# Reordering TensorE's products inside one step of a fused graph-attention and message-passing kernel

## The edit

The same operations are issued, in another order within a step.

- TensorE: the message product stands behind the odd taps instead of ahead of them. The even taps run as one set of nine instead of five and four, the product W_HN (`ghn`) follows them, then the second flips, and then the distances. The pair taps run as five and four instead of three, two and four, and message passing stands behind the spreading instead of ahead of the pair taps.
- ScalarE: the copies of the second flips stand ahead of the exponential of the distances.
- VectorE: `odd_sums` stands ahead of the message bias, and `even_sums` behind the fourth row maximum.

```diff
@@ -611,11 +611,11 @@
                     high_qk(0, p)
                     high_qk(1, p)
                 exp(t, 2)
+                copy_probT(1)
                 if has(l):
                     groups(act, dist_full, l)
                     groups(act, AT_made, l - 1)
                     nc.scalar.activation(ps_dist, ps_dist, ACT.Exp, scale=2.0).then_inc(near_made, 1)
-                copy_probT(1)
                 exp(t, 3)
                 copy_probT(2)
                 if has(t):
@@ -837,18 +837,19 @@
                     low_qk(1, p)
                     row_max(t, 1)
                     denominator(t, 0)
+                    odd_sums()
                     if has(l):
                         groups(dve, msg_full, l)
                         groups(dve, nmp_full, l - 1)
                         V_.tensor_tensor(msg[:, :, :], ps_msg.rearrange("p (b n) -> p b n", b=G),
                                          msg_bias[:, :].unsqueeze(1).broadcast_to([P, G, P]), ALU.add
                                          ).then_inc(msg_added, 1)
-                    odd_sums()
                     add_edge(t, 2)
                     row_max(t, 2)
                     denominator(t, 1)
                     add_edge(t, 3)
                     row_max(t, 3)
+                    even_sums()
                     denominator(t, 2)
                 if has(l):
                     groups(dve, near_made, l)
@@ -861,7 +862,6 @@
                     count(dve, out_st[q], (t - 2 - q) * 8)
                     V_.tensor_tensor(out_t[:, q].rearrange("p b n -> p (b n)"), ps_outT,
                                      x2[:, q].rearrange("p b n -> p (b n)"), ALU.add).then_inc(out_made, 1)
-                even_sums()
                 denominator(t, 3)
                 if has(t + 2):
                     moments_1(t + 2, q)
@@ -1155,24 +1155,29 @@
                 if not opening:
                     project(0, p)
                     project(1, p)
-                if has(l):
-                    for b in range(G):
-                        sl = slice(b * P, (b + 1) * P)
-                        last = mm(ps_msg[:, sl], h2[:, 1 - q, sl], w_full[:, W_MSG, :], start=True, stop=True)
-                    last.then_inc(msg_full, 1)
                 if closing(t):
                     groups(pe, z_tanh_made, l - 1)
                     three(ps_ghn, W_HN, h2T, True, True).then_inc(ghn_full, 1)
                     groups(pe, r_tanh_made, l - 1)
                     three(ps_r, W_HR, h2T, True, False)
                 odd_taps()
+                if has(l):
+                    for b in range(G):
+                        sl = slice(b * P, (b + 1) * P)
+                        last = mm(ps_msg[:, sl], h2[:, 1 - q, sl], w_full[:, W_MSG, :], start=True, stop=True)
+                    last.then_inc(msg_full, 1)
                 scores(t, 2, q)
                 scores(t, 3, q)
                 flip(0)
                 if opening:
                     project(0, p)
                     project(1, p)
-                even_taps(0, 5)
+                even_taps(0, EVEN_TAPS)
+                if has(l) and not closing(t):
+                    groups(pe, edge_added, t, G)
+                    groups(pe, z_tanh_made, l - 1)
+                    three(ps_ghn, W_HN, h2T, True, True).then_inc(ghn_full, 1)
+                flip(1)
                 if has(l):
 
                     groups(pe, odd_taken, l)
@@ -1180,12 +1185,6 @@
                     for b in range(G):
                         last = mm(ps_dist[:, b * P:(b + 1) * P], U[:, b], V[:, b], start=True, stop=True)
                     last.then_inc(dist_full, 1)
-                flip(1)
-                even_taps(5, EVEN_TAPS)
-                if has(l) and not closing(t):
-                    groups(pe, edge_added, t, G)
-                    groups(pe, z_tanh_made, l - 1)
-                    three(ps_ghn, W_HN, h2T, True, True).then_inc(ghn_full, 1)
                 if has(t - 2):
                     groups(pe, oT_made, t - 2)
                     groups(pe, edge_added, t, G)
@@ -1194,13 +1193,7 @@
                 weigh(0)
                 weigh(1)
                 flip(2)
-                if has(l):
-                    groups(pe, AT_made, l)
-                    groups(pe, msg_made, l)
-                    for b in range(G):
-                        last = mm(ps_nmp[:, b * P:(b + 1) * P], msg[:, b], AT[:, b], start=True, stop=True)
-                    last.then_inc(nmp_full, 1)
-                pair_taps(0, 3)
+                pair_taps(0, 5)
                 flip(3)
                 if has(t):
                     groups(pe, rden_widened, t)
@@ -1210,7 +1203,12 @@
                             ps_spread[:, b * P:(b + 1) * P],
                             rden_wide[:, b * H:(b + 1) * H, :].rearrange("p h d -> p (h d)"), ident[:, :])
                     last.then_inc(spread_full, 1)
-                pair_taps(3, 5)
+                if has(l):
+                    groups(pe, AT_made, l)
+                    groups(pe, msg_made, l)
+                    for b in range(G):
+                        last = mm(ps_nmp[:, b * P:(b + 1) * P], msg[:, b], AT[:, b], start=True, stop=True)
+                    last.then_inc(nmp_full, 1)
                 weigh(2)
                 weigh(3)
                 if isinstance(t, int) and t == -1:
```

## What the kernel has to compute

```python
def reference(x, adj, ...):
    h = jnp.maximum(_layernorm(x), 0.0)
    x = x + _L0_gnn_ref(h, adj, adj, W_q, W_k, W_v, W_e, W_o)
    h = jnp.maximum(_layernorm(x), 0.0)
    x = x + _L1_gnn_ref(h, adj, ...)
    return x

# _L0_gnn_ref
scores = einsum('bhid,bhjd->bhij', q, k) / sqrt(HD) + einsum('bij,h->bhij', edge, W_e[:, 0])
scores = where(adj_mask[:, None], scores, -inf)
out = einsum('bhij,bhjd->bhid', softmax(scores), v)
return out.transpose(0, 2, 1, 3).reshape(b, n, D) @ W_o.T

# _L1_gnn_ref
h = relu(_bn(_conv1d(xc, conv1_w, 0), ...))
h = _bn(_conv1d(h, conv2_w, 8), ...)               # 17 taps
x_conv = transpose(relu(h + xc), (0, 2, 1))
s = x @ w_se.T + b_se
dist = sq[:, :, None] + sq[:, None, :] - 2.0 * einsum('bnd,bmd->bnm', s, s)
A = exp(-dist) * mask
msg = relu(x @ w_msg.T + b_msg)
x_nmp = einsum('bnm,bmd->bnd', A, msg)
gi, gh = concatenate([x_conv, x_nmp], -1) @ w_ih.T + b_ih, x @ w_hh.T + b_hh
r, z = sigmoid(gi_r + gh_r), sigmoid(gi_z + gh_z)
nn_ = tanh(gi_n + r * gh_n)
return (1.0 - z) * nn_ + z * x
```

## Where the time went without the edit

| what | value |
|---|---|
| median of three executions | 611.29 us (610.48 to 611.78) |
| the profiled execution: time, span | 615.35 us, 613.6 us |
| TensorE busy | 568.9 us, 93% of the span |
| ScalarE busy | 472.5 us, 77% |
| GpSimd busy | 452.7 us, 74% |
| VectorE busy | 427.9 us, 70% |
| chain of work that ended last | PE 85%, ACT 6%, DVE 3%, the rest 6% |
| largest groups on that chain | taps (L1056) 17%, flips (L1103) 9%, weigh (L1115) 5%, odd taps (L1066) 5% |

### Profiler output for the unedited kernel

The page is one execution under the profiler, slowest core; times in us unless marked ns, Lnnn a source line. Parts: engine busy times, 40 slices in busy tenths (PEclk is TensorE's granted clock), DMA queues, the critical chain, the costliest instruction groups (busy, mean ns, idle before and its releaser), DMA issues.

```text
span 613.6 us, 14920 instructions
## 1 busy us (share of the span) xinstructions
PE 568.9 (93%) x4922; PEld 510.4 (83%) x4922; DVE 427.9 (70%) x984; ACT 472.5 (77%) x1534; POOL 452.7 (74%) x322
## 2 busy tenths in 40 slices
PE   3486689999999999999999999999999999999994
PEld 2365588989989898989899898989899898989792
DVE  3582567868686877878686868778685868586524
ACT  2376396978789796979788896969797888969431
POOL 6938277887979797978879797979888797963140
PEclk9855699999999999999999999999999999999998
DMA  6919172654628192735537291827355371900000
GB/s 195 220 37 220 38 192 52 175 103 128 134 95 179 34 215 60 182 75 164 105 121 142 78 196 34 208 66 177 81 154 106 124 131 61 198 19 19 1 20 17
DMA packets 51532, 69.85 MB, mean 114 GB/s; under 512 B 4537, under 2 KB 38992, under 8 KB 47280
## 3 DMA queue, kind: packets, MB, share of 16 engines
q1 hardware_dynamic: 51504, 69.50, 46.9%
HBM read 48.32 MB, written 20.97 MB: 113 GB/s over the span
## 4 chain that ended last, share of the span: by engine, by line
PE 85%; ACT 6%; DVE 3%; SPq 2%; issue 2%; DMA 1%; POOL 0%; DVEq 0%; ACTq 0%
PE ps L1056 17%; PE ps_t L1103 9%; PE ps_s L1115 5%; PE ps L1066 5%; PE ps_s L1014 4%; PE ps_s L1261 3%; ACT prob L539 3%; PE ps_s L1228 3%; PE ps L1069 2%; PE ps_t L1027 2%; PE ps_s L982 2%; PE ps L1201 2%; PE ps L1161 2%; PE ps L1181 2%; PE ps_s L1123 2%; PE ps_s L1125 2%
## 5 line engine op out<-in xcount | busy, mean ns | idle before, releaser
L539 ACT ACTIVATE prob<-prob,minus_max 128x128 f32<-128x128 f32 x512 | 198.0, 393 | 47.7 <-DVE minus_max L782 47.7
L416 POOL TENSOR_TENSOR prob<-prob,neg 128x1024 f32<-128x1024 f32 x64 | 152.8, 2388 | 5.0
L412 POOL TENSOR_TENSOR prob<-adj_t,we 128x1024 f32<-128x1024 f32 x64 | 121.4, 1897 | 31.0 <-PE ps_t L1103 26.3
L539 ACT ACTIVATION_READ_ACCUMULATOR prob<-prob,minus_max 128x1 f32 x512 | 98.6, 192 | 0.0
L782 DVE TENSOR_REDUCE minus_max<-prob 128x8 f32<-128x1024 f32 x64 | 77.9, 1217 | 1.6
L1103 PE MATMUL ps_t<-ident,prob 128*128 128x128 f32 x512 | 71.6, 285 | 0.6 <-ACT probT L551 0.6
L551 ACT ACTIVATE probT<-ps_t 128x512 f32<-128x512 f32 x128 | 68.7, 590 | 0.9 <-PE ps_t L1103 0.5
L1103 PEld LDWEIGHTS ps_t<-ident,prob 128*128 128x128 f32 x512 | 58.4, 145 | 6.7 <-issue 3.6
L737 DVE TENSOR_TENSOR prob<-ps_s,prob 128x1024 f32<-128x1024 f32 x48 | 57.6, 1200 | 0.1
L469 POOL TENSOR_TENSOR rstd<-ve,minus_half 128x4 f32<-128x4 f32 x16 | 16.3, 1018 | 46.0 <-DVE ve L895 46.0
L789 DVE RECIPROCAL rden<-sums 128x8 f32<-128x8 f32 x64 | 12.7, 198 | 52.4 <-ACT prob L539 52.4
(11 more groups left out here) (200 smaller groups left out, 1680.8 us busy)
## 6 DMA issues: line engine op xcount, KB each, us to landing
Q<-qk_dram SPq DMA_DIRECT2D x64, 256.0 KB, 4.5
qk_dram<-q_split SPq DMA_DIRECT2D x16, 512.0 KB, 2.8
qk_dram<-k_split SPq DMA_DIRECT2D x16, 512.0 KB, 3.5
K<-qk_dram SPq DMA_DIRECT2D x32, 256.0 KB, 7.5
K<-qk_dram SPq DMA_DIRECT2D x64, 128.0 KB, 7.9
xt<-in_x_dram SPq DMA_DIRECT2D x16, 256.0 KB, 4.8
adj_t<-in_adj_dram SPq DMA_DIRECT2D x16, 256.0 KB, 2.7
xr<-in_x_dram SPq DMA_DIRECT2D x16, 256.0 KB, 2.8
```

Of the source, the lines that this page charges most:

```text
L412: gp.tensor_tensor(prob[:, b], adj_t[:, parity, b].unsqueeze(1).broadcast_to([P, H, P]), we[:, :].unsqueeze(2).broadcast_to([P, H, P]), AL ...
L416: gp.tensor_tensor(prob[:, b], prob[:, b], neg[:, b].unsqueeze(1).broadcast_to([P, H, P]), ALU.add).then_inc(edge_made, 1)
L539: last = nc.scalar.activation(prob[:, b, h], prob[:, b, h], ACT.Exp, bias=minus_max[:, b, h:h + 1], accum_out=sums[:, b, h:h + 1])
```

## Expected

TensorE was taken to bound the steady steps, ScalarE almost as closely. A gain of 0.09 us a step, about 1.4 us over 15 steps, gave 609.9 us, savings ahead of the spreading counted lost; predicted 609.8 us, range 605.8 to 612.2.

## On the chip

Slower: a run takes 0.85% more time than it did.

The changed kernel takes 617.91 us (median of six executions, 614.71 to 619.41) where the kernel before takes 611.60 us (six executions). The ratio is 1.0085 with a 95% interval of 1.0064 to 1.0105: it is slower by 5.2 us, between 3.9 and 6.4 us. The two medians lie 6.3 us apart; where this document says by how much a kernel is slower, it goes by the ratio. The prediction was 609.8 us with a range of 605.8 to 612.2 us.

The account below looks back on a forecast made before the run.

Parts of the forecast that it names:

- savings ahead of it are lost: Ahead of the spreading in steady steps: an estimated 0.2 to 0.4 us a step saved on TensorE becomes a wait for ScalarE.
- the sum behind the spreading: TensorE from the spreading on: six pair-tap matmuls leave (0.90 us), message passing comes in (0.81 us), gaining 0.09 us a step.
- new waits were unlikely: In the steady step: moving message passing and the message product was thought unlikely to bring new waits; no size given.
- the message bias still ends ahead of the even taps: VectorE's message bias would still be finished before TensorE's even taps start, so no new wait there; no size given.
- the loop: Period-setting chain: spreading along TensorE to the last gate products, where ScalarE had waited 1.40 us, then ScalarE to the next widening.
- message passing is needed only by the gates several us later: Behind the spreading: message passing's result would be read only by the gates, so its later place adds no wait.
- Fewer changes between float32 and float32r: Around even taps and pair taps, changes between run types go: estimated 0.2 to 0.4 us a step ahead of the spreading.
- The rival that was named: Second flips too late for ScalarE, idling about 0.2 us a step: about 613 us; chance given for slower overall 0.14.

## Review

### Why the prediction was wrong

The kernel became slower by 5.2 us (3.9 to 6.4) where a gain of about 1.5 us was forecast. There are two main causes: message passing now stands behind the point where TensorE meets ScalarE, in exchange for cheaper taps (3.6 us when this is done alone), and the message product no longer stands ahead of the odd taps in the first and last steps (3.4 us alone). Together they cost less than their sum.

**The first cause: message passing was moved from a place ahead of a wait to one behind it, in exchange for taps that are cheaper than it is.** The prediction said that TensorE reaches the spreading only when ScalarE has widened the reciprocal sums, so that savings ahead of it are lost. That was right. The widening ended 0.05 to 0.06 us ahead of the spreading in both kernels, and with message passing moved behind the spreading without taking the two pair taps (six matmuls) from there, each step grew by 0.94 us (33.88 to 34.82) while a wait of 0.70 us for ScalarE's copies appeared in it. The step that failed is the sum behind the spreading: "six pair-tap matmuls leave, 0.90 us, and message passing comes in, 0.81 us", for a gain of 0.09 us a step. Message passing costs 0.99 us there, and the spreading 0.49 us instead of 0.41. So it is 1.48 us in place of 1.31, a loss of 0.17 us a step, which is 2.2 us over the 13 steady steps. With this exchange alone the kernel took 615.55 us, 3.6 us over the one before, with a step of 34.07 us, and its closing step lost 0.9 us.

Both terms were read as the distance from one start to the next, and such a distance belongs in part to the neighbours. The lines behind this are two taps of the kernel before, with weigh starting at 333.38 us, and the distances and the transposes behind them in the kernel after:

```profile
333.05 0.28 PE L1056 MATMUL ps<-pair_lo,w_hi 128*128 128x256 f32 x1
333.17 0.28 PE L1056 MATMUL ps<-pair_hi,w_lo 128*128 128x256 f32 x1
```

```profile
326.31 1.06 PE L1186 MATMUL ps<-V,U 128*128 128x128 f32 x8
327.21 0.60 PE L982 MATMUL ps_s<-ident,oT 128*128 128x128 f32 x4
```

A tap among taps takes 0.12 us to the next start. The first tap behind a float32 product takes 0.20 to 0.21: some 0.08 us of the product are booked there, so message passing at 0.81 us ahead of taps was really about 0.89, and the six taps held 0.08 us of the spreading. The last tap ahead of weigh takes 0.21 as well. Weigh uses the array in another shape (128 by 32, where the taps and message passing have 128 by 128), and whatever stands right ahead of it is longer by about 0.09 us: the spreading takes 0.58 us there and 0.49 ahead of message passing, and message passing takes 0.99 where the distances, eight float32 matmuls of the same size, take 0.90 ahead of transposes. Without their neighbours' parts the six taps are 0.72 us (six times 0.12) and message passing is 0.90, which gives the 0.17 to 0.18 us. The 0.09 us ahead of weigh was paid in both kernels and is not what made the step longer. The Trainium skill, "TensorEngine Tiling (Array Packing)", section Key Properties, says that a change of the tiling mode drains TensorE. The traces agree in that a tap, a spreading and a product all take about 0.09 us longer ahead of weigh; that it is a drain that costs this was not tested apart from the order of operations.

**The second cause: in the first and last steps the message product had filled a wait, or its result was needed soon.** The prediction looked at one steady step, said that new waits were unlikely, and so put them at nothing. On TensorE that holds in the steady steps: with the message product alone behind the odd taps the step stayed at 33.88 us. But the first step that has message passing, the last attention step and the closing one have less other work around the first convolution and the odd taps than the steady ones. In the first message step TensorE came to wait 2.01 us instead of 0.92 for ScalarE's relu, and then the granted clock fell: 0.78 on average over 7.74 us, where the same matmuls took 5.22 us at 1.00 before. By the end of the step a part of this is made up. From the end of the projections to the next output product the changed kernel took 25.59 us, and 23.81 with the product put back in this step and two more: 1.8 us. With the product moved alone it was 24.87 us against 23.44 in the kernel before, and against 23.65 in the kernel with only the even taps rearranged: 1.2 to 1.4 us. The long wait and the fall of the clock were there in both profiled kernels that have the product behind the odd taps in this step (7.74 and 7.75 us), and in none of the six that have it ahead of them: 5.22 us in the kernel before, 5.39 us in the changed kernel with the product put back, and 5.32 to 5.42 us in the four others. The Trainium skill, "TensorE: Matmul & The Clock Gate", section "HAM oscillation — how this bites in real kernels", describes waits in every pass of a loop that send the clock down, so that the matmuls behind them start cold. The traces agree in the direction, a wait and then a lower clock, but not in the kind of wait: the ones described there are longer and come back in every pass, and here one of 2.01 us was followed by the fall.

The last attention step is 0.39 us longer with the product moved alone, and 0.48 us longer in the changed kernel than with the product put back there. In the closing step the product comes later than VectorE could use it, and the even taps wait 0.78 us for the message bias, so "the message bias still ends ahead of the even taps" was right for the steady steps and wrong there; with the product moved alone this step is 1.04 us longer. With the message product moved alone the kernel took 615.19 us, 3.4 us over the one before.

**What the prediction said of waits and of the loop.** One new wait does come back in every steady step: the prediction held that message passing is needed only by the gates several us later, but ScalarE splits its result first and waits 0.20 us for it. It costs nothing, as ScalarE still has 1.41 us to spare ahead of the gates. The loop also passes from TensorE to ScalarE later than the prediction put it, at the first convolution, where ScalarE waits 0.17 us, and not at the last gate products. That changes neither the pieces behind the spreading nor the sum.

**Fewer changes between float32 and float32r.** The prediction put an estimated 0.2 to 0.4 us a step of savings ahead of the spreading, from no row, and counted them as lost. In the stretch that could be compared they don't exist: from the first even tap to the output transposes the same operations took 5.81 us before and 5.84 us after, though a float32 stretch less stands in the middle. What looks like the price of such a change, the first tap's 0.20 us instead of 0.12, is the tail of the float32 product ahead of it: the second flips take 0.79 us to the next start ahead of taps and 0.87 ahead of another float32 product.

**The rival that was named**, that the second flips come too late for ScalarE, did not occur. With the even taps, the flips and ScalarE's order changed alone, the step was 33.87 to 33.91 us long and the kernel took 612.70 us, ratio 1.0015 (0.9994 to 1.0037).

**What stays open** is how the causes add up. The parts alone come to 3.4, 3.6 and 0.9 us, 7.9 in all, and the whole change to 5.2 (3.9 to 6.4). The closing step explains a part: alone they add 1.04, 0.90 and 0.27 us to it, 2.2 us, and together 1.63 us. In the trace of the whole change the clock had also fallen in that step (2.56 us for products that took 1.40 us at full clock), so a part of the 1.63 us may be that execution's own. Single executions of one kernel spread over 3 to 6 us, and the starts alone, up to the first output product, differ by 4.3 us between the traces (54.4 to 58.7), so the rest can't be settled with these runs. Whether the clock also falls in the first message step in the executions that have no trace was not seen.

### What to carry to other kernels

When an engine works through one list per step and waits for another at a fixed point, price the exchange behind that point alone, and price each piece by the whole stretch up to an operation that is the same in both orders, in the new neighbourhood; a piece's distance to the next start belongs in part to its neighbours. Look also at the steps at both ends of the loop: an operation that seems free to move in the steady step may be all that fills a wait where the neighbours' work is missing, and a fall of the clock behind the wait can add as much again as the wait itself.

### What the runs showed of the hardware that was not expected

- One wait of 2.01 us, at the end of the kernel's slow start, was followed by a low granted clock, 0.60 from 76 to 80 us in the changed kernel and 0.58 from 75 to 79 us with the message product moved alone; waits of 0.92 to 1.14 us at the same point, in six other traces, were not.
- In the closing step of the changed kernel's trace the clock fell as well: six matmuls (W_HN and r) took 2.56 us at 0.50, and 1.40 us at 1.00 in the kernel with the message product moved alone. That was seen in one trace only:

```profile
585.53:588.09 2.56, 2.56 (x8) 1.99 (x7) 0.00 (x0) 2.55 (x5) 2.56 (x3) 0.50 0.00 0
```

```profile
581.37:582.77 1.40, 1.40 (x7) 1.13 (x6) 0.00 (x0) 1.40 (x3) 1.40 (x2) 1.00 0.00 0
```

- The same four graphs of message passing (eight float32 matmul records) take 0.81 us from start to next start ahead of taps, 0.91 us between scores and taps, and 0.99 us ahead of weigh. What stands right ahead of weigh, a tap, a spreading or a product, is about 0.09 us longer for it.
